# Transposing attention probabilities in two 64-row tiles at once, with a new order of steps

**Profile.** One profiled execution on the slowest core, in us unless ns is written; L12 is line 12 of the kernel. 1 busy time (PEld: TensorE's weight loads), 2 busy tenths in 40 slices (PEclk: granted clock), 3 DMA queues, 4 the chain that ended last, 5 costly groups with the idle time before them and its releaser, 6 DMA issues.

```text
span 1187.7 us, 20024 instructions
## 1 busy us (share of the span) xinstructions
PE 1121.5 (94%) x6910; PEld 737.7 (62%) x6910; DVE 787.9 (66%) x1607; ACT 827.4 (70%) x1949; POOL 445.0 (37%) x367
## 2 busy tenths in 40 slices
PE   3799999999999999999999999999999999999955
PEld 3566557566675566556665666766665766666544
DVE  4545765897578965798757865685648663775354
ACT  2377786768757786777857688679768777779601
POOL 2554555986569754895115400030002100130021
PEclk9599999999999999999999999999999999999977
DMA  6312101100000000100110017100000100000000
GB/s 187 97 41 90 54 19 58 42 19 19 28 19 19 19 26 12 28 28 19 37 55 19 28 51 101 28 28 13 25 19 19 28 16 22 20 19 19 28 1 9
DMA packets 48579, 41.82 MB, mean 35 GB/s; under 512 B 21216, under 2 KB 34400, under 8 KB 48480
## 3 DMA queue, kind: packets, MB, share of 16 engines
q1 hardware_dynamic: 47904, 39.50, 11.8%
q10 hardware_dynamic: 576, 1.05, 0.3%
HBM read 33.98 MB, written 6.55 MB: 34 GB/s over the span
## 4 chain that ended last, share of the span: by engine, by line
PE 87%; DVE 6%; ACT 3%; POOL 1%; issue 1%; DMA 1%; SPq 0%; DVEq 0%; ACTq 0%; POOLq 0%
PE pj_bank L999 19%; PE o_bank L1022 18%; PE s_pair L988 17%; PE pj_bank L867 7%; PE pj_bank L868 5%; PE pj_bank L869 5%; PE pj_bank L1034 5%; PE pj_bank L1068 3%; PE pj_bank L1084 2%; ACT arena L1225 1%; DVE h_f L1415 1%; PE pj_bank L1048 1%; PE pj_bank L944 1%; PE pj_bank L1007 1%; DVE rot_b L1448 1%
## 5 line engine op out<-in xcount | busy, mean ns | idle before, releaser
L1225 ACT ACTIVATE arena<-s_pair,negmax 128x512 f32<-128x512 f32 x512 | 351.3, 699 | 63.4 <-DVE negmax L1466 62.8
L1466 DVE TENSOR_REDUCE negmax<-s_pair 128x2 f32<-128x1024 f32 x256 | 305.3, 1211 | 100.2 <-PE s_pair L988 99.7
L1235 ACT COPY arena<-pj_bank 128x512 f32<-128x512 f32 x512 | 276.1, 601 | 93.0 <-PE pj_bank L999 92.5
L999 PEld LDWEIGHTS pj_bank<-ident,arena 128*128 128x128 f32 x2048 | 224.3, 141 | 95.3 <-issue 53.1
L999 PE MATMUL pj_bank<-ident,arena 128*128 128x128 f32 x2048 | 272.7, 278 | 1.5 <-ACT cqT L1271 1.0
L1022 PE MATMUL o_bank<-arena,v_sb 128*64 128x512 f32 x1024 | 247.9, 605 | 0.0
L822 POOL TENSOR_TENSOR c_probs<-c_probs,c_negmax 128x512 f32<-128x512 f32 x32 | 33.6, 1050 | 360.0 <-DVE c_negmax L1495 359.9
L792 POOL TENSOR_TENSOR rot_b<-rot_b,rope_cs 128x512 f32<-128x512 f32 x96 | 125.1, 1303 | 23.0 <-DVE rot_b L1448 22.8
L1022 PEld LDWEIGHTS o_bank<-arena,v_sb 128*64 128x64 f32 x1024 | 62.1, 136 | 110.2 <-issue 102.7
L988 PE MATMUL s_pair<-k_hi,q_hi 64*128 64x512 f32 x512 | 120.6, 457 | 4.1 <-ACT arena L1225 3.0
L1225 ACT ACTIVATION_READ_ACCUMULATOR arena<-s_pair,negmax 128x1 f32 x512 | 108.7, 212 | 0.0
(11 more groups left out here) (171 smaller groups left out, 1658.8 us busy)
## 6 DMA issues: line engine op xcount, KB each, us to landing
r_sb<-r_s SPq DMA_DIRECT2D x128, 128.0 KB, 2.9
stage<-w SPq DMA_DIRECT2D x11, 256.0 KB, 3.4
vw_s<-x_new SPq DMA_DIRECT2D x8, 256.0 KB, 2.8
vw<-vw_s SPq DMA_DIRECT2D x32, 64.0 KB, 2.2
arena<-w ACTq DMA_DIRECT2D x4, 256.0 KB, 4.6
x_sb<-x SPq DMA_DIRECT2D x4, 256.0 KB, 2.9
cqT<-w SPq DMA_DIRECT2D x2, 512.0 KB, 8.2
wo<-w SPq DMA_DIRECT2D x2, 512.0 KB, 8.0
```

Of the source, the lines that this page charges most:

```text
L999: ins = pe.transpose(pj("t", g, i)[:, t * P:(t + 1) * P], probs[:, g % 2, t, head, kt * P:(kt + 1) * P], ident[:, :])
L1225: act.activation(probs[:, g % 2, t, head, :], scores("sm", g, t)[:, head, :], ACT.Exp, bias=negmax[:, g % 2, t, head:head + 1], accum_out= ...
L1235: act.copy(probsT[:, i // 2, i % 2, :], pj("t", g, i)).then_inc(S["pt_made"], 1)
L1466: dve.tensor_reduce(negmax[:, g % 2, t, :], scores("sm", g, t)[:, :, :], AX_X, ALU.max, negate=True).then_inc(S["max_made"], 1)
```

**Old kernel.**

| | before |
|---|---|
| time, median of 3 runs | 1189.19 us (1188.5 to 1189.92) |
| the profiled execution's own time | 1189.54 us |
| its span | 1187.7 us |
| TensorE matmul busy | 1121.5 us, 94%, 6910 instructions |
| TensorE weight load busy | 737.7 us, 62% |
| ScalarE busy | 827.4 us, 70% |
| VectorE busy | 787.9 us, 66% |
| GpSimd busy | 445.0 us, 37% |
| chain that ended last | PE 87%, DVE 6%, ACT 3% |
| of it, transposes of probabilities (L999) | 19% |
| mean granted TensorE clock | 0.974 |

**Computes.**

```python
q = _heads(xq @ wq)                      # (4, 16, 512, 64)
k, v = jnp.split(ctx @ wkv, 2, axis=-1)  # heads of k and v alike
...
sim = jnp.einsum('bhnd,bhmd->bhnm', q, k) * DH ** (-0.5)
a = jax.nn.softmax(sim, axis=-1)         # (4, 16, 512, 512)
o = jnp.einsum('bhnm,bhmd->bhnd', a, v)
return o.transpose(0, 2, 1, 3).reshape(b, n, MID) @ wo + bo
```

**Modification.** One step `t` made one bank: four 128 x 128 transposes of one head. Now two steps stand side by side in the list and are one piece of work that fills two banks: for both heads and four query tiles, the upper 64 queries (rows 0 to 63 of the array) go to one bank and the lower 64 (rows 64 to 127) to the other, as transposes of 64 rows by 128 columns. There are 4,096 such transposes instead of 2,048. ScalarE still copies 512 banks of 128 x 512; each copy now writes stretches of 64 columns to `probsT`, every second one. The times of all steps are new.

```diff
-TOGETHER = {"sm": 2, "av": 2}
+TOGETHER = {"sm": 2, "av": 2, "t": 2}
...
             def turn_probs(g, i):
 
-                kt, head = i // 2, i % 2
-                if kt == 0:
-                    pe.wait_ge(S["exp_made"], at("exp_made", "exp", g, 2 * QT - 2 + head))
+                kt, last = i // 2, i % 2
+                if i < 2:
+                    pe.wait_ge(S["exp_made"], at("exp_made", "exp", g, 2 * QT - 2 + last))
                 claim("t", g, i)
-                for t in range(QT):
-                    ins = pe.transpose(pj("t", g, i)[:, t * P:(t + 1) * P],
-                                       probs[:, g % 2, t, head, kt * P:(kt + 1) * P], ident[:, :])
-                ins.then_inc(S["pj_full"], 1)
+                if not last:
+                    return
+                for head in range(2):
+                    for t in range(QT):
+                        for r in range(2):
+                            at_ = (head * QT + t) * DH
+                            ins = pe.transpose(pj("t", g, i - 1 + r)[:, at_:at_ + DH],
+                                               probs[half(r), g % 2, t, head, kt * P:(kt + 1) * P],
+                                               ident[half(r), half(r)])
+                            if head == 1 and t == QT - 1:
+                                ins.then_inc(S["pj_full"], 1)
...
-                act.copy(probsT[:, i // 2, i % 2, :], pj("t", g, i)).then_inc(S["pt_made"], 1)
+                r = i % 2
+                act.copy(probsT[:, i // 2, :, :].rearrange("p h (t r c) -> p (h t) r c", r=2, c=DH)[:, :, r, :],
+                         pj("t", g, i).rearrange("p (a c) -> p a c", c=DH)).then_inc(S["pt_made"], 1)
```

Of the times, those of scores, transposes, their copies and weighted sums, first for the first layer and then for the second (a step of `sm` and `av`, and now of `t`, stands for two):

```diff
-        "sm": (-3.662, 6.781),
-        "t": (14.03, 14.869, 15.431, 15.619, 15.685, 17.712, 19.179, 21.782),
-        "tc": (13.534, 14.621, 14.716, 15.278, 15.618, 18.709, 18.965, 21.419),
-        "av": (17.625, 23.835),
+        "sm": (-7.442, 2.989),
+        "t": (7.54, 8.022, 8.996, 9.525),
+        "tc": (7.277, 7.446, 7.47, 7.61, 8.047, 9.171, 9.939, 10.145),
+        "av": (9.272, 23.171),
...
-        "sm": (-2.263, 4.618),
-        "t": (12.993, 15.726, 15.762, 15.866, 16.132, 16.577, 18.256, 19.377),
-        "tc": (13.173, 14.077, 14.351, 14.639, 15.921, 16.424, 17.858, 19.126),
-        "av": (18.274, 25.078),
+        "sm": (-4.152, 2.624),
+        "t": (11.633, 19.313, 20.357, 20.485),
+        "tc": (12.591, 12.733, 19.324, 19.385, 20.555, 21.12, 21.661, 22.005),
+        "av": (20.473, 26.045),
```

More of the change, by code:

```diff
@@ L108 @@
-        "tc": (13.534, 14.621, 14.716, 15.278, 15.618, 18.709, 18.965, 21.419),
-        "av": (17.625, 23.835),
-        "o": (32.844,),
-        "rd": (19.025,),
+        "q": (-30.349,),
+        "rot_q": (-28.462,),
+        "hi_q": (-24.023,),
+        "lo_q": (-19.006,),
+        "k": (-19.194,),
+        "rot_k": (-16.232,),
+        "hi_k": (-10.456,),
+        "lo_k": (-11.103,),
+        "sm": (-7.442, 2.989),
+        "max": (-0.238, -0.056, 3.978, 4.06),
+        "exp": (-3.362, -1.898, -0.404, -0.35, 4.036, 4.485, 4.923, 5.635),
@@ L112 @@
+        "recip": (7.595,),
+        "r": (9.936,),
+        "rc": (10.574,),
+        "t": (7.54, 8.022, 8.996, 9.525),
+        "tc": (7.277, 7.446, 7.47, 7.61, 8.047, 9.171, 9.939, 10.145),
+        "av": (9.272, 23.171),
+        "o": (24.894,),
+        "rd": (16.802,),
     },
     False: {
[L114 to L119, removed]
-        "sm": (-2.263, 4.618),
-        "max": (8.036, 8.941, 14.229, 14.453),
@@ L122 @@
[L122 to L125, removed]
-        "t": (12.993, 15.726, 15.762, 15.866, 16.132, 16.577, 18.256, 19.377),
-        "tc": (13.173, 14.077, 14.351, 14.639, 15.921, 16.424, 17.858, 19.126),
-        "av": (18.274, 25.078),
-        "o": (32.947,),
-        "rd": (18.542,),
+        "q": (-10.697,),
+        "hi_q": (-10.269,),
+        "lo_q": (-8.547,),
+        "k": (-9.857,),
@@ new lines @@
+        "hi_k": (-9.924,),
+        "lo_k": (-8.001,),
+        "sm": (-4.152, 2.624),
+        "max": (-4.382, -3.624, 3.99, 5.138),
+        "exp": (-3.958, -2.918, -2.766, -1.76, 4.578, 4.661, 5.543, 8.361),
+        "recip": (17.392,),
+        "r": (20.358,),
+        "rc": (21.028,),
+        "t": (11.633, 19.313, 20.357, 20.485),
+        "tc": (12.591, 12.733, 19.324, 19.385, 20.555, 21.12, 21.661, 22.005),
+        "av": (20.473, 26.045),
+        "o": (28.078,),
+        "rd": (26.594,),
@@ L134 @@
     True: {
[L135 to L178, removed]
+        "norm0": (-42.435,),
+        "root0": (-40.207, -37.113, -36.738, -35.069),
+        "normalise0": (-34.855,),
+        "turn0": (-32.352,),
@@ new lines @@
+        "shift0": (-32.314,),
+        "high0": (-32.577,),
+        "low0": (-35.683,),
+        "v": (-14.095, -12.023, 5.22, 5.733, 29.567, 31.092, 35.871, 52.09),
+        "bias0": (11.934,),
+        "out": (143.56, 143.637, 143.679, 143.769),
+        "res0": (147.296,),
+        "norm1": (147.73,),
+        "root1": (149.524, 149.928, 149.972, 150.168),
+        "normalise1": (151.19,),
+        "bias1": (190.99,),
+        "turn1": (155.984,),
+        "shift1": (156.315,),
+        "high1": (155.806,),
@@ new lines @@
+        "low1": (155.604,),
+        "load": (85.044,),
+        "cq": (159.282, 161.42, 166.953, 171.57, 175.354, 178.51, 192.116, 195.087),
+        "rot_cq": (158.989, 161.801, 169.175, 170.532, 176.278, 180.831, 193.05, 196.278),
+        "cs": (166.593, 173.955, 189.377, 209.248),
+        "turn_c": (168.682, 176.264, 190.81, 209.881),
+        "cmax": (169.01, 178.434, 203.018, 211.984),
+        "csub": (168.572, 187.429, 200.705, 209.699),
+        "cexp": (174.913, 190.192, 206.905, 212.537),
@@ new lines @@
+        "csum": (177.065, 197.984, 212.97, 213.286),
+        "cnorm": (185.116, 194.291, 210.261, 213.128),
+        "turn_p": (188.279, 206.598, 214.262, 216.961),
+        "cout": (218.039, 220.651, 221.08, 221.508),
+        "res1": (221.771,),
+        "norm2": (221.922,),
+        "root2": (223.766, 225.518, 225.585, 226.522),
+        "normalise2": (227.419,),
+        "bias2": (229.313,),
+        "turn2": (229.498,),
+        "shift2": (229.073,),
+        "high2": (229.312,),
+        "low2": (233.069,),
@@ L179 @@
+        "gate": (231.076, 231.81, 232.101, 232.496),
+        "gelu": (231.939, 232.191, 232.345, 233.539),
+        "fout": (236.115, 237.265, 239.568, 239.862),
+        "res2": (241.359,),
     },
     False: {
[L181 to L223, removed]
+        "norm0": (-33.296,),
+        "root0": (-31.852, -28.474, -28.048, -27.246),
@@ new lines @@
+        "normalise0": (-25.759,),
+        "turn0": (-20.725,),
+        "shift0": (-16.607,),
+        "high0": (-13.573,),
+        "low0": (-10.199,),
+        "v": (-10.08, 2.045, 17.057, 19.744, 58.672, 64.315, 65.033, 85.566),
+        "bias0": (29.297,),
+        "out": (149.93, 150.897, 151.98, 152.894),
+        "res0": (153.694,),
+        "norm1": (153.916,),
+        "root1": (153.961, 154.52, 155.202, 155.909),
+        "normalise1": (156.907,),
+        "bias1": (218.891,),
+        "turn1": (156.403,),
@@ new lines @@
+        "shift1": (157.641,),
+        "high1": (157.601,),
+        "low1": (157.769,),
+        "cs": (159.8, 171.21, 171.303, 175.042),
+        "turn_c": (158.155, 168.107, 173.488, 176.055),
+        "cmax": (159.463, 170.42, 173.689, 183.879),
+        "csub": (133.4, 176.604, 185.246, 194.432),
+        "cexp": (164.587, 173.532, 176.121, 189.901),
+        "csum": (164.932, 174.823, 176.787, 187.541),
+        "cnorm": (165.058, 193.466, 215.178, 215.719),
+        "turn_p": (173.361, 175.672, 190.963, 193.569),
@@ new lines @@
+        "cout": (191.301, 191.601, 191.744, 192.584),
+        "res1": (194.431,),
+        "norm2": (194.581,),
+        "root2": (195.515, 196.754, 196.894, 198.34),
+        "normalise2": (200.203,),
+        "bias2": (245.921,),
+        "turn2": (204.089,),
+        "shift2": (202.658,),
+        "high2": (206.972,),
+        "low2": (208.922,),
+        "gate": (211.686, 214.021, 214.09, 215.226),
+        "gelu": (212.781, 213.649, 214.521, 215.626),
+        "up": (213.83, 214.344, 229.18, 236.817),
@@ L224 @@
+        "hid": (214.085, 215.685, 232.993, 241.453),
+        "fout": (251.953, 252.175, 252.717, 256.586),
+        "res2": (258.931,),
     },
@@ L226 @@
 ONCE_TIMES = {
-    ("ada", 0): (-292.82,),
-    ("vecs", 0): (-222.343,),
+    ("ada", 0): (-372.786,),
+    ("vecs", 0): (-227.539,),
     ("whi",): (
-        -240.846, -191.312, -98.484, -89.563, -40.514, -38.183, -29.83, -19.657, 26.768, 437.504, 455.013, 470.176,
-        519.471, 535.229, 563.747, 631.623, 642.148),
+        -248.264, -132.642, -93.135, -91.774, -79.444, -54.271, -23.729, -9.449, 3.321, 430.645, 467.267, 478.023,
+        518.345, 520.338, 585.522, 625.633, 672.85),
     ("wlo",): (
-        -230.488, -78.922, -42.854, -20.295, -8.664, -5.177, -2.921, 34.283, 34.571, 470.25, 491.683, 519.49,
```

(36 more changed lines are left out.)

**Predicted.** The prediction took TensorE, busy 94% of the span, to bound the kernel. From 1189 us it took 70 us of cheaper transposes and added 5 us for ScalarE as next limit: 1124 us, range 1075 to 1180 us.

**Effect.** Run time went up by 7.7%.

The changed kernel takes 1282.47 us (1275.48 to 1285.8, 4 runs) against 1189.56 us before (1188.5 to 1190.95): 1.077 times as long, interval 1.0749 to 1.0797, or 93 us slower. The profiled execution has a span of 1280.6 us.

What follows compares the result with a forecast made beforehand.

Steps and rivals of the forecast that it cites:

- The step that TensorE, busy 94%, bounds the kernel: Whole kernel: TensorE is busy 94% of the span and the chain of waits runs through it for 87%.
- The step that two half transposes run at once: Transposes of probabilities on TensorE: a pair of halves takes 0.06 us, bound by the load, instead of 0.114; 110 us less work.
- The step that 70 us of it arrive: Both layers: of 110 us less TensorE work, 32 x 0.9 us arrive in the first layer and 32 x 1.3 in the second.
- the step on bank claims: Transpose steps: each claims two of three banks at once, filled in 0.24 us, so neighbouring steps wait for copies of 0.51 us.
- The sum started from 1189 us: Total: 1189 - 70 + 5 = 1124 us, with no term for the new order as such.
- The step that ScalarE becomes the next limit: ScalarE, whole kernel: its load rises from 70% to about 74% and it becomes the next limit, 5 us given back.
- The way to slower that I named: Transposes bound by their copies throughout: 4.1 us a pair instead of 3.65, 29 us more, 1218 us; chance of slower 0.16.

**Why the prediction was wrong.**

**Main cause.** The change made the kernel 93 us slower because its new order of steps leaves TensorE waiting: with the new order and the old 128 x 128 transposes the kernel took 1287 us, 98 us over the 1189 us of before. The cheaper transposes returned only 5 us of that (1282 us), the balance of two effects: up to the end of the first layer's last self-attention they cost 17 us more, and from there on they gave 22 us back. In the changed kernel TensorE does 36.9 us less and idles 129.8 us more.

**The step that TensorE, busy 94%, bounds the kernel, so that work taken from it is time.** TensorE was the limit in the kernel before, whose order kept it fed, idle for 66 us in all. In the changed kernel TensorE idles for 196 us and the chain of waits goes through VectorE and ScalarE for 31%.

**The step that two half transposes run at once, a pair in 0.06 us instead of 0.114, for 110 us less work.** The mechanism held. A pair takes 0.069 us in a fill, the records of all transposes fell from 272.7 to 187.2 us, and from the start of a fill of two banks to the next work of the same array shape it is 0.53 us instead of 0.95. TensorE's busy time fell by 36.9 us only, as other work took longer at the lower clock level: the records of the weighted sums cover 263.2 us instead of 247.9.

**The step that 70 us of it arrive.** Here the step on bank claims failed. The prediction had one step fill two banks in 0.24 us; eight pairs at its own 0.06 us are 0.48 us, and a measured fill takes 0.71 us. It put three near fills at about 2.6 us to the weighted sum, the pace of copies that follow each other without a gap. They have gaps: the two banks of a fill end together, there are three banks, and the next fill needs one that is being copied. Near fills start 1.45 us apart, where two banks took 0.95 us before. Three cost 2 x 1.45 + 0.65 = 3.55 us, more than the 2.84 us of the six steps they replace. Two kernels in the old order, with the transpose steps joined in twos, show it with all times the same: the one filled by 128 x 128 transposes took 1215.0 us, the one filled by half transposes 1275.5 us, with 92 us of waits for copies. The prediction expected about 0.9 us a pair in the first layer and 1.3 us in the second. With the new order held, the first layer lost 17 us and the rest of the kernel gained 22 us. The Trainium skill names the limit on its page "TensorEngine Tiling (Array Packing)", section "PSUM Bottleneck": "Tiling speeds up TensorE but not PSUM evacuation". The trace agrees, with 0.51 us a copy in a row before and 0.54 us after. It shows one thing more: filling two banks at once took the overlap of fills and copies away.

**The sum started from 1189 us, so the new order as such was put at nothing.** This is the step that failed most. The change sets every time of every step anew, and the prediction priced the order only where transposes stand next to each other, without a reason for leaving out the rest. It measured 98 us. With the new order and the old transposes TensorE's idle time rose by 69 us and its busy time by 28.8 us. Of its waits, 43.9 us are scores waiting for exponentials: in the first layer as little as one projection and one small transpose (some 1.1 us) stand between the two score steps of a pair, and the maxima and exponentials between them take 3.8 us from start to start. In the changed kernel:

```profile
276.15 0.48 PE L988 MATMUL s_pair<-k_hi,q_hi 64*128 64x512 f32 x2
...
277.14 2.36 DVE L1475 TENSOR_REDUCE negmax<-s_pair 128x2 f32<-128x1024 f32 x2 [2.08 <-PE s_pair L988]
...
278.48 0.69 ACT L1232 ACTIVATE arena<-s_pair,negmax 128x512 f32<-128x512 f32 x1 [0.19 <-DVE negmax L1475]
...
279.98 0.50 PE L988 MATMUL s_pair<-k_hi,q_hi 64*128 64x512 f32 x2 [1.29 <-ACT arena L1232]
```

The order before put transposes and a weighted sum of the previous pair there, and scores waited for exponentials 3.0 us in all. Moving a weighted sum into the stretch, behind the small transpose, cut these waits from 43.9 to 30.9 us and the time by only 6 us, from 1287 to 1281. The 13 us came back almost whole as waits for rotations and for the low part of k, and TensorE idled for 134.1 us instead of 135.2. So this wait is not shown to be a cause by itself; where it was filled, it moved on. The other waits are spread: 27.2 us ahead of the transposes that follow the layer norm (20.6 us before), waits for rotations, for values and for exponentials ahead of the transposes, and work at the lower clock level. With two levels, a mean granted clock of 0.943 instead of 0.974 gives an estimate of (0.057 x 1280.6 - 0.026 x 1187.7) / 0.5 = 84 us more at the lower one in the changed kernel. Which decision of the order causes the loss is open. Three edits of one to three times each, with the old transposes, moved the 1287 us to 1286, 1281 and 1321 us.

**The two causes don't add.** In the old order, with steps joined, the new transposes cost 60 us; in the new order they return 5 us. The new order parts the fills, and waits for copies are 37 us in it instead of 92 us. Joining the steps cost 26 us in the old order; what it costs in the new one was not measured, and is part of the 98 us.

**The step that ScalarE becomes the next limit, for 5 us.** ScalarE had 833.7 us of work in a longer span, 65% instead of 70%. It was in the way as the engine that empties banks and makes exponentials in its order, not by its load.

**The way to slower that I named**, transposes bound by their copies throughout, 1218 us, was near the mechanism of the transposes and too cheap: it counted a copy rate of 0.51 us a bank, not a round trip of 1.45 us for two. It said nothing of the new order, which cost more. The range, up to 1180 us, left no room for the order.

**What to carry to other kernels.**

When a diff moves every step of a fixed order, price the order as a change of its own: list TensorE's work between each step and the one that needs its result through other engines, and compare it with that round trip. That list alone does not settle it, as filling one such gap gave back 6 of 98 us here; a kernel with the new order and nothing else new does. A faster fill helps only while its banks can be emptied under the next one; with three banks, filling two that end together turns a pipeline into turn-taking. And before a step is moved in one engine's list, look at what stands behind its result in the others' lists: a 0.26 us copy whose input came late held back four exponentials here, until 1.7 us after their maxima.

**What the runs showed of the hardware.**

- Transposes of float32 on 64 rows run two at a time in the two halves of the array's rows: 16 in 0.71 us, into two banks, a pair every 0.069 us where one 128 x 128 transpose took 0.114 us.
- The copy with every second stretch of 64 columns as its output takes as long as the plain one: 590 ns against 601 ns on average.
- Score steps that directly follow 16 half transposes start 0.53 us after the first of them, a projection or weighted sum on all 128 rows 0.65 us after. The difference of some 0.1 us goes with the change of array shape; no run here varies the shape alone.
- Waits of under 1 us can be followed by the lower clock level, but need not be. In the old order with half transposes, behind three fills with waits of 0.76 and 0.74 us, the granted clock averaged 0.64 (974.5 to 979.3 us) and the eight passes of a weighted sum took 2.98 us, against 1.94 us elsewhere in the same trace. In the changed kernel, behind three fills with waits of 0.76 and 0.32 us, the clock stayed at 1.00 (251 to 258 us) and they took 1.94 us.
